# Replicated delta kept in SBUF, one load for each tile, weights in six pieces, and new orders for five engines

## The diff under test

- `delta_rep` has a place for each of the eight tiles of delta instead of two in turn, so no load waits for decays.
- The DRAM copy of delta and of C is laid out such that one transfer with a repeated source loads a tile (four before). Delta is stored for each 128 channels, straight after its softplus.
- The 1e21 marks fall away. The decays are made for all positions but the first one of a direction, into a buffer whose edge columns hold zeros.
- `du` is made for each 128 channels; of `f0`, 1 to 3 are GpSimd's.
- One expansion of B (`f0:diag1`) moves from VectorE to GpSimd, with a copy on ScalarE out of PSUM first.
- The weights of the feed-forward part, four transfers late in SyncE's list, become six; five of them are issued ahead of the first store of delta.
- Of the 40 products with C, VectorE keeps one (eight before).
- The lists of all five engines are new.

```diff
-ON_DVE = (3, 7, 11, 15, 27, 31, ALL_UNITS - 2, ALL_UNITS - 1)
+ON_DVE = (39,)
...
-    "sp": steps("c00 cl00 rep_direct c01 dstore01 rep1 affine dstore02 rep2 c10 rep3 cl01 dstore10 c11 rep4 ffn cl10 rep5 "
-                 "dstore12 rep6 cl11 rep7 rep8 rep9 out0 out1 out2"),
+    "sp": steps("affine ffn1 ffn2 ffn3 ffn0 c00 ffn5 rep_direct dstore01 cl00 dstore02 rep01 dstore03 c01 rep02 cl01 c11 "
+                 "c10 cl11 rep03 dstore11 ffn4 dstore12 dstore10 cl10 dstore13 rep12 rep11 rep10 rep13 out0 out2 out1"),
...
-    "pool": steps("f0:rstd f1:rstd prod0 prod1 prod2 f0:du2 f0:mark2 prod4 prod5 prod6 prod8 prod9 prod10 prod12 prod13 "
-                 "f1:du0 f1:mark0 prod14 f1:du2 f1:mark2 prod16 prod17 prod18 prod19 b0:rstd_a prod20 prod21 prod22 prod23 "
...
+    "pool": steps("f0:rstd w3 f1:rstd f0:du1 f0:du3 f0:du2 f0:diag1 prod0 prod1 prod2 prod3 prod4 prod5 prod6 prod7 f1:du1 "
+                 "f1:du2 f1:du0 prod8 prod9 prod10 prod11 prod12 f1:du3 prod13 prod14 prod15 prod16 prod17 prod18 prod19 "
...
-        REP = sb("delta_rep", [128, NREP, NR, L])
+        REP = sb("delta_rep", [128, SEQS, NQ, NR, L])
-        DA = sb("decays", [128, NDA, NK * L])
+        DA = sb("decays", [128, NDA, NK * L + 1])
...
-            def delta_store(s, g):
-                group = [t for t in GROUPS[s] if t[0] == g][0]
-                q = slice(g, group[-1] + 1)
-                done(sp, "dve" if s == 0 and g < DT else "pool", f"f{s}:mark{g}")
-                sp.dma_start(delta_dram[s, q].rearrange("q p l -> p q l"), DEL[:, s, q, :]).then_inc(delta_out[s][g], 16)
+            def delta_store(s, q):
+                done(sp, "act", f"f{s}:sp{q}")
+                sp.dma_start(delta_dram[s, q].rearrange("c r l -> r c l"),
+                             DEL[:, s, q, :]).then_inc(delta_out[s][q], 16)
...
-            def rep_load(n):
-                s, q, _, _ = TILES[n]
-                group = [g for g in GROUPS[s] if q in g][0]
-                sp.wait_ge(delta_out[s][group[0]], 16)
-                if n >= NREP:
-                    sp.wait_ge(dA_ready, (n - NREP + 1) * NR)
-                for j in range(NJ):
-                    sp.dma_start(REP[DW * j:DW * (j + 1), n % NREP, :, :],
-                                 delta_dram[s, q].rearrange("(r p) l -> p r l", p=DW)) \
-                        .then_inc(rep_in[n % NREP], 16)
+            def rep_load(s, q):
+                sp.wait_ge(delta_out[s][q], 16)
+                rows = delta_dram[s, q].rearrange("(a c) r l -> a c (r l)", a=1).to_broadcast([NJ, DW, NR * L])
+                sp.dma_start(REP[:, s, q, :, :].rearrange("p r l -> p (r l)"), rows).then_inc(rep_in[s][q], 16)
...
-                    load(h1T[:, :, :], w["h1_t"], w_ffn)
-                    load(h2T[:, :, :], w["h2_t"], w_ffn)
+                        of, to = (("h1_t", h1T), ("h2_t", h2T))[(piece - 2) // 2]
+                        half = slice(HT // 2 * (piece % 2), HT // 2 * (piece % 2 + 1))
+                        load(to[:, half, :], w[of][:, half, :], w_ffn)
...
-                nc.gpsimd.memset(DEL[:, s, g[0]:g[-1] + 1, first:first + 1], FAR).then_inc(counts("pool", step), 1)
+                nc.gpsimd.tensor_tensor(DG[:, n, :, :, :].rearrange("p g m t -> p (g m) t"),
+                                        eyes[:, :].rearrange("p (a t) -> p a t", a=1).to_broadcast(by),
+                                        BT[:, n, :].rearrange("p (m a) -> p m a", a=1).to_broadcast(by),
+                                        ALU.mult).then_inc(counts("pool", step), 1)
...
+            nc.gpsimd.memset(DA[:, :, ::L], 0.0).then_inc(edges_ok, 1)
...
+                lo, hi, pitch = l + (d == 0 and not l), l + n - d, L if l else n
+                delta_ = psum("f0:rep_delta")[:, L * u + lo:L * u + hi] if u < NEAR else REP[:, s, q, r, lo:hi]
                 for k in range(NK):
-                    i_ = act_fn(decays(u)[:, n * k:n * (k + 1)], delta_,
+                    i_ = act_fn(DA[:, u % NDA, pitch * k + 1:pitch * k + 1 + hi - lo], delta_,
                                 ACT.Exp, scale=AR[:, NR * q + r, k:k + 1])
```

More of the change, by code:

```diff
@@ L30 @@
 EPS = 1e-5
-LEAST_A = 1e-18
-FAR = 1e21
 NDA = 3
@@ L37 @@
 GT = L // NG
-NREP = 2
 NW = 3
@@ L43 @@
 NTAIL = 5
-GROUPS = (((0,), (1,), (2, 3)), ((0, 1), (2, 3)))
 def steps(text):
@@ L60 @@
 ALL_UNITS = NR * len(TILES)
-ON_DVE = (3, 7, 11, 15, 27, 31, ALL_UNITS - 2, ALL_UNITS - 1)
+ON_DVE = (39,)
 BACKS = ((0, (0, 1)), (1, (0,)), (1, (1,)))
 ORDER = {
-    "pe": steps("f0:xT taps f0:in1 f0:in0 f0:in3 f0:in2 f0:z0 f0:z1 f0:xd0 we f0:dt0 f0:bt1 f0:xd1 f0:dt1 f0:bt0 f0:dut0 "
[9 rows of a table removed]
-    "act": steps("f0:xT tables_exp a_exp tables_silu f0:silu_u1 f0:silu_u0 f0:silu_z1 f0:silu_z0 f0:silu_u3 f0:xd0 "
[12 rows of a table removed]
-    "dve": steps("f0:stats f0:aggr f0:var f0:norm fold tap_cols d_diag f0:conv1 f0:conv0 f0:conv3 f0:conv2 f1:stats f1:aggr "
[12 rows of a table removed]
-    "pool": steps("f0:rstd f1:rstd prod0 prod1 prod2 f0:du2 f0:mark2 prod4 prod5 prod6 prod8 prod9 prod10 prod12 prod13 "
[3 rows of a table removed]
-    "sp": steps("c00 cl00 rep_direct c01 dstore01 rep1 affine dstore02 rep2 c10 rep3 cl01 dstore10 c11 rep4 ffn cl10 rep5 "
-                 "dstore12 rep6 cl11 rep7 rep8 rep9 out0 out1 out2"),
+    "pe": steps("f0:xT taps f0:in0 f0:in1 f0:in2 f0:in3 f0:z0 f0:z1 we f0:xd0 f0:dt0 f0:bt1 f0:xd1 f0:dt1 f1:xT f0:bt0 "
[9 rows of a table added]
+    "act": steps("f0:xT f0:silu_u0 f0:silu_z0 f0:silu_u1 f0:xd0 f0:silu_u2 f0:silu_z1 f0:silu_u3 tables_softplus f0:sp0 "
[12 rows of a table added]
+    "dve": steps("f0:stats f0:aggr f0:var f0:norm fold d_diag tap_cols f0:conv0 f0:conv1 f0:conv2 f0:conv3 f1:stats p12 "
[11 rows of a table added]
+    "pool": steps("f0:rstd w3 f1:rstd f0:du1 f0:du3 f0:du2 f0:diag1 prod0 prod1 prod2 prod3 prod4 prod5 prod6 prod7 f1:du1 "
[4 rows of a table added]
+    "sp": steps("affine ffn1 ffn2 ffn3 ffn0 c00 ffn5 rep_direct dstore01 cl00 dstore02 rep01 dstore03 c01 rep02 cl01 c11 "
+                 "c10 cl11 rep03 dstore11 ffn4 dstore12 dstore10 cl10 dstore13 rep12 rep11 rep10 rep13 out0 out2 out1"),
 }
@@ L179, in readers @@
     return {"in": [("dve", f"{s}:conv{n}")], "z": [("act", f"{s}:silu_z{n}")], "xd": [("act", f"{s}:xd{n}")],
-            "dt": [("act", f"{s}:sp{n}")], "bt": [("dve", f"{s}:diag{n}")],
+            "dt": [("act", f"{s}:sp{n}")], "bt": [("act", step) if step in ORDER["act"] else ("dve", f"{s}:diag{n}")],
             "dut": [("act", step)], "a": [("act", f"{s}:silu{n}")],
@@ L212, in build @@
     ALU, ACT, AX = mybir.AluOpType, mybir.ActivationFunctionType, mybir.AxisListType
-    c_dram = nc.dram_tensor("c_rows", (SEQS, 2, NS, L), f32).ap()
-    delta_dram = nc.dram_tensor("delta_rows", (SEQS, NQ, 128, L), f32).ap()
+    c_dram = nc.dram_tensor("c_rows", (SEQS, 2, NJ, NK, L), f32).ap()
+    delta_dram = nc.dram_tensor("delta_rows", (SEQS, NQ, DW, NR, L), f32).ap()
     x_seq = x.rearrange("s (h p) c -> s p h c", p=128)
@@ L232, in build @@
         PR = sb("prod", [128, 2, NR, NK, L])
+        BT = sb("b_t", [128, 2, NG * NS // 2])
         AR = sb("a_rep", [128, 2 * DT * NR, NK])
@@ L297, in decays @@
         def decays(u):
-            return DA[:, u % NDA, 0:NK * unit(u)[5]]
+            s, q, d, r, l, n = unit(u)
+            if l:
+                return DA[:, u % NDA, 0:NK * L].rearrange("p (k l) -> p k l", l=L)[:, :, 1:1 + n]
+            return DA[:, u % NDA, d:d + NK * n]
         def dbu(u):
@@ L317, in build @@
         w_front, w_comb, w_w3, w_affine, w_ffn = (sem(n) for n in ("w_front", "w_comb", "w_w3", "w_affine", "w_ffn"))
-        const_ok, zeros_ok, picked = sem("const_ok"), sem("zeros_ok"), sem("picked")
+        const_ok, zeros_ok, picked, edges_ok = (sem(n) for n in ("const_ok", "zeros_ok", "picked", "edges_ok"))
         TAKEN = {(e, k): sem(f"{e}_{k}") for e in ("pe", "act", "dve", "pool") for k in STREAMS + ("setup",)}
@@ L326, in build @@
         sums_done, gated = sem("sums_done"), sem("gated")
-        rep_first, rep_in = [sem(f"rep_first{r}") for r in range(NEAR, NR)], [sem(f"rep_in{i}") for i in range(NREP)]
-        delta_out = [{g[0]: sem(f"delta_out{s}_{g[0]}") for g in GROUPS[s]} for s in range(SEQS)]
+        rep_first = [sem(f"rep_first{r}") for r in range(NEAR, NR)]
+        rep_in = [[sem(f"rep_in{s}_{q}") for q in range(NQ)] for s in range(SEQS)]
+        delta_out = [[sem(f"delta_out{s}_{q}") for q in range(NQ)] for s in range(SEQS)]
         c_out = [[sem(f"c_out{s}_{d}") for d in range(2)] for s in range(SEQS)]
@@ L338, in rep_ready @@
         def rep_ready(eng, u):
-            n = u // NR
+            s, q, d, r, l, n = unit(u)
             if u < NEAR:
                 done(eng, "pe", "f0:rep_delta")
-            elif n == 0:
+            elif u < NR:
                 eng.wait_ge(rep_first[u - NEAR], 16 * NJ)
-            elif u % NR == 0:
-                eng.wait_ge(rep_in[n % NREP], 16 * NJ * ((n + 1) // NREP))
+            else:
```

(123 more changed lines are left out.)

## What the kernel has to compute

```python
def _mamba(x, ...):                       # D_INNER 256, D_STATE 16, D_CONV 4, DT_RANK 8
    xi, z = jnp.split(x @ in_w.T, 2, axis=-1)
    u = silu(causal_conv(xi, conv_w) + conv_b)
    dt, Bm, Cm = split(u @ xproj_w.T)     # 8, 16, 16
    delta = softplus(dt @ dt_w.T + dt_b)
    dA = exp(einsum('bld,dn->bldn', delta, -exp(Alog)))
    dBu = einsum('bld,bln,bld->bldn', delta, Bm, u)
    h = a * h + b                         # for each l: a = dA[l], b = dBu[l]
    ys = einsum('bdn,bn->bd', h, c)       # c = Cm[l]
    return (ys + u * Dp) * silu(z) @ out_w.T

out = concat([mamba_fw(n(x)) + n(x), flip(mamba_bw(flip(n(x))) + flip(n(x)))]) @ proj_w.T + proj_b
x = x + layernorm(layernorm(out) * ln_w + ln_b)
h = silu(w1(n(x))) * w2(n(x))             # 128 -> 512
x = x + layernorm(w3(gelu(h2(gelu(h1(h))))))
```

## Where the time went without the edit

| | before |
|---|---|
| time, median of 3 | 194.92 us |
| profiled execution, its own time | 195.58 us |
| its span, slowest core | 193.7 us (cores: 187.6 to 193.7) |
| mean granted TensorE clock, that core | 0.908 |
| TensorE matmuls busy | 148.7 us (77%) |
| VectorE busy | 143.0 us (74%) |
| ScalarE busy | 114.8 us (59%) |
| GpSimd busy | 80.0 us (41%) |

### One profiled run, no edit

How to read it: one execution, slowest core, us unless ns; L and a number is a source line. 1 busy time by engine, 2 the same in 40 slices (tenths; PEclk the granted TensorE clock), 3 DMA queues, 4 the chain that set the end, 5 groups by cost and what they waited for, 6 DMA issues and landing times.

```text
span 193.7 us, 7767 instructions; the slowest of 8 cores (187.6 to 193.7 us)
## 1 busy us (share of the span) xinstructions
PE 148.7 (77%) x3390; PEld 114.0 (59%) x3390; DVE 143.0 (74%) x228; ACT 114.8 (59%) x259; POOL 80.0 (41%) x73
## 2 busy tenths in 40 slices
PE   7768888659698744997202978184999999999991
PEld 7455665437474531685101756162758788899991
DVE  2799798958999899978204699999998985443005
ACT  2647691895996890129007976892999830493150
POOL 6000149033530999900019978419463922201002
PEclk9969999988999995799955699759999999999998
DMA  4661424403234000469983903003000000000000
GB/s 77 137 129 33 112 61 114 40 8 116 50 109 118 3 7 0 117 146 307 232 184 109 222 10 113 3 0 113 3 3 0 3 3 0 0 5 29 0 3 27
DMA packets 13091, 13.32 MB, mean 69 GB/s; under 512 B 2224, under 2 KB 12280, under 8 KB 12800
## 3 DMA queue, kind: packets, MB, share of 16 engines
q1 hardware_dynamic: 13056, 12.81, 27.1%
HBM read 11.29 MB, written 1.25 MB: 65 GB/s over the span
## 4 chain that ended last, share of the span: by engine, by line
PE 31%; DVE 22%; issue 19%; ACT 11%; SPq 7%; DMA 6%; POOL 2%; DVEq 0%; ACTq 0%; POOLq 0%
DVE prod L833 12%; PE bank L1030 9%; ACT decays L619 6%; DVE normed L675 4%; ACT L540 4%; PE dbu L893 3%; DMA z_t<-in_in_t_dram 3%; SPq L356 3%; SPq L394 3%; PE dbu L1030 3%; DMA delta_rows<-delta 3%; PE y L912 2%; DVE prod L826 2%; PE bank L1036 1%; PE bank L1000 1%
## 5 line engine op out<-in xcount | busy, mean ns | idle before, releaser
L833 DVE TENSOR_TENSOR_SCAN prod<-decays,dbu 128x1024 f32<-128x1024 f32 (+1 forms) x32 | 63.3, 2006 | 17.5 <-ACT decays L619 14.6
L517 POOL TENSOR_TENSOR prod<-prod,c_rep 128x1024 f32<-128x1024 f32 (+1 forms) x32 | 60.9, 1915 | 29.9 <-DVE prod L833 15.7
L619 ACT ACTIVATE decays<-delta_rep,a_rep 128x256 f32<-128x256 f32 (+1 forms) x152 | 56.3, 452 | 23.4 <-issue 15.9
L893 PE MATMUL dbu<-b_on_diagonals,du_t 64*32 64x128 f32 x2048 | 42.0, 289 | 25.8 <-DVE prod L833 17.2
L893 PEld LDWEIGHTS dbu<-b_on_diagonals,du_t 64*32 64x32 f32 x2048 | 30.3, 111 | 37.9 <-DVE prod L833 28.1
L453 POOL TENSOR_TENSOR rstd<-var_eps,minus_half 128x1 f32<-128x1 f32 (+1 forms) x14 | 8.6, 616 | 53.9 <-DVE var_eps L668 53.9
L540 ACT ACT_TABLE_LOAD x21 | 26.9, 1283 | 1.1 <-PEq L1092 0.7
L912 PE MATMUL y<-prod,fold 128*32 128x256 f32 (+1 forms) x320 | 18.3, 377 | 3.5 <-DVE prod L840 3.4
L912 PEld LDWEIGHTS y<-prod,fold 128*32 128x32 f32 x320 | 10.7, 123 | 10.2 <-DVE prod L840 4.8
L826 DVE TENSOR_TENSOR_SCAN prod<-decays,state_between_stretches,dbu 128x128 f32<-128x128 f32 x32 | 12.4, 456 | 0.9 <-ACT decays L619 0.9
L590 ACT ACTIVATE du_t<-bank 128x512 f32<-128x512 f32 x8 | 4.8, 594 | 13.7 <-PE bank L990 13.7
(11 more groups left out here) (108 smaller groups left out, 197.8 us busy)
## 6 DMA issues: line engine op xcount, KB each, us to landing
delta_rep<-delta_rows SPq DMA_DIRECT2D x36, 128.0 KB, 2.7
c_rep<-c_rows SPq DMA_DIRECT2D x16, 128.0 KB, 3.7
h_t<-in_h_t_dram SPq DMA_DIRECT2D x2, 1024.0 KB, 11.7
w_t<-in_w_t_dram SPq DMA_DIRECT2D x3, 256.0 KB, 5.0
delta_rows<-delta SPq DMA_DIRECT2D x3, 256.0 KB, 3.0
x_tok<-in_x_dram SPq DMA_DIRECT2D x2, 128.0 KB, 3.1
in_t<-in_in_t_dram SPq DMA_DIRECT2D x2, 128.0 KB, 3.5
z_t<-in_in_t_dram SPq DMA_DIRECT2D x1, 256.0 KB, 5.9
```

The costliest lines, as they stand in the source:

```text
L517: nc.gpsimd.tensor_tensor(state(u), state(u), CR[:, s, d, :, l:l + n], ALU.mult).then_inc(pool_prod_ready, 1)
L619: i_ = act_fn(decays(u)[:, n * k:n * (k + 1)], delta_, ACT.Exp, scale=AR[:, NR * q + r, k:k + 1])
L833: nc.vector.tensor_tensor_scan(h_, a_, b_, 0.0, ALU.mult, ALU.add).then_inc(scan_done, 1)
L893: i_ = mm(o, DUT[rows, q, g, DW * r:DW * (r + 1)], DG[rows, d, g, j:NS // 2:NJ, :], start=True, stop=True)
```

## On the chip

Slower: a run takes 2.6% more time than it did.

The changed kernel takes 199.99 us (median of 4 runs, 199.49 to 200.13) against 194.79 us for the kernel before: ratio 1.0262, 95% interval 1.0192 to 1.0333. It is slower by about 5 us, where 13 us less had been forecast; the interval lies above 1, and whether the loss is over 2% it leaves open.

A forecast was written before the change was run, and what follows sets the result against it. It took the scan stretch, about 24 to 152 us, as the bound, its costliest gap at the passage to the second sequence. 194.9 - 11.3 - 3 + 1 = 181.6 us; predicted 181 us, range 174 to 188 us.

The forecast's parts named there:

- So I take out the 11.3 us gap whole.: Passage to the second sequence: the 11.29 us gap before a decay, after the store of delta, goes entirely.
- a tile comes by one issue instead of four: Loads in SyncE's queue: fewer issues per tile, one of the reasons given for removing the 11.3 us gap.
- I credit 3 us of the 10.5.: Scan stretch: VectorE sheds seven products, about 10.5 of 11.8 us, of which 3 us count as kernel time saved.
- the 97 to 99 us that were forecast: GpSimd's busy time, up from 80 us through added products and one expansion of B, still fitting in the scan stretch.
- the strongest way to a slower kernel: GpSimd's 39 products become what everything waits for and early weights delay first loads: 195.6 us; no separate chance given.
- The first scan may come about 1 us later.: Start of the scan stretch: about 1 us lost, because more of both sequences' front is laid ahead.
- the sum of 181.6 us: Whole kernel: 194.9 us less 11.3 for the gap, less 3 for VectorE, plus 1 for the first scan.
- The early 1.5 MB of weights hold up the first loads: Kernel start: early weights delay first loads, costing 1 us in the 195.6 us case; no separate chance given.
- stays as it is: TensorE's tail from 155 us on: no change expected.

## Afterwards

### Why the prediction was wrong

The main cause of the measured outcome is that each load of replicated delta and of C became one transfer with a leading (outermost) dimension of 4, and such a transfer keeps four of the sixteen DMA engines busy (25.9% of 16 from 70 to 98 us, at 106 GB/s). Eleven loads of 512 KB then fill the queue almost without a break from 30 to 101 us. With the loads issued as four transfers of 32 partitions again, and every other part of the change kept, the kernel took 185.66 us instead of 199.99 us, while the kernel before took 196.15 and 194.79 us beside them. With the narrow transfers alone put into the kernel before, it took 228.96 us, against 199.75 us for the same kernel with four transfers.

- **The gap at the passage to the second sequence: "So I take out the 11.3 us gap whole."** This is the step that failed. The prediction counted issues, buffers and orders, and took the transfer time as given: "a tile comes by one issue instead of four". What limits a load here is not its issue (0.43 us before) but how many engines carry it. The gap did not go; it became 15.7 us on every core, the wait for the third of the last four narrow loads. With the loads in four transfers each it is 3.2 us at most, so the buffers and the orders did what the step says of them. The trace before the change could have warned: four transfers of 128 KB landed in 2.7 us each, overlapping, and with the large weights the DMA moved 312 GB/s with all engines busy (86 to 92 us). Four of sixteen engines at that rate would be 78 GB/s (an estimate); 106 GB/s was measured.
- **VectorE gives up seven products: "I credit 3 us of the 10.5."** The work moved as said, with two sizes off. The one product that VectorE kept is a half one of 0.7 us, so it gave up 11.1 us of 11.8. And 1.9 us for a product on GpSimd is a mean over whole and half units; a whole one takes 2.4 us, and the seven added 14.6 us instead of 13. VectorE's busy time fell by 8.9 us in all. GpSimd came to 97.3 us, inside the 97 to 99 us that were forecast. It did not become the limit, as the strongest way to a slower kernel that the prediction named had it: its products wait 17.9 us for scans. With narrow loads the freed time of VectorE turned into waiting for decays (scans idle 30.1 us instead of 17.5). With the loads in four transfers the scans idle 11.6 us, and from the start of the first scan to that of the last it takes 115.0 us, against 131.9 us before. No run separates the 3 us in this from the rest.
- **"The first scan may come about 1 us later."** Mis-sized: it comes 3.7 to 8.4 us after the 24.5 us of before, over the cores. The early weights are not the whole of it, since with the weights moved behind all loads the first scan is still at 28.0 to 29.6 us. A large part is a wait that the prediction did not have: in that kernel the first decays wait 2.4 to 2.6 us on every core for VectorE's negation of A, which stands until GpSimd's new expansion of B has ended (the last part tells this). Up to 3.3 us more on some cores came with the early weights. Taking the measured ratio 0.9492 of the kernel with four transfers, which is 184.9 us at 194.79, the sum of 181.6 us would have been missed by 3.3 us. That is about the size of this term; that it is this term is not shown.
- **"The early 1.5 MB of weights hold up the first loads", the other half of that way to a slower kernel.** (The five pieces ahead of the first store of delta are 2.0 MB; 1.5 MB stand ahead of the first store of C.) They were no loss for the whole: moving them behind all loads gave 201.81 us with narrow transfers (ratio 1.0311, against 1.0262), and with four transfers it cost 3 us (0.9657 against 0.9492).
- **The tail on TensorE "stays as it is".** It did: from the start of the last scan to the end of the span are 36.8 us, against 37.3 us before.

### What to carry to other kernels

Merging several transfers into one saves issues of half a microsecond, and here it cost 40 to 60% of the bandwidth (106 GB/s, against 170 to 270 in the peaks of the same loads in four transfers). Look at the leading dimension of both sides, of stores as well as loads, and where a broadcast or a new layout puts a 4 there, keep the transfers apart. In a profile the narrow transfers were seen as a DMA share that stays flat at a quarter, with the small stores behind them taking 10 to 15 us. And when a change removes a wait in a queue, cost what the queue carries anew, since a later load still has to pass everything ahead of it.

### What the runs showed of the hardware that was not expected

- One of VectorE's small instructions, the negation of A (128x64), takes 0.19 us in the kernel before and 2.48 us in the changed one. In the timeline it ends with the expansion of B that now runs on GpSimd:

```profile
22.14 3.62 POOL L464 TENSOR_TENSOR b_on_diagonals<-two_small_idents,b_t 128x2048 f32<-128x2048 f32 x1
...
23.32 2.48 DVE L791 TENSOR_SCALAR a_rep<-a_rep 128x64 f32<-128x64 f32 x1
```

  GpSimd ends at 25.76 us and VectorE at 25.80; on another core it is 26.82 and 26.88. With the loads in four transfers, where GpSimd starts 2.3 us later, it is 28.10 and 28.15 us. The Trainium skill, "SBUF — State Buffer", states in "SBUF: two separate sides" that a two-port operation of VectorE and a GpSimd operation exclude one another, and that the later one "fully blocks". The trace agrees in all these places: about 2.3 us of waiting, on each of the eight cores. With the loads in four transfers the first decays wait 2.6 us for this instruction, ahead of the first scan. No run took the expansion away from GpSimd in the changed kernel.
- Four engines moved more each than sixteen did: 106 GB/s on 4.1 engines is 26 GB/s for each. In the kernel before, with all 16 busy from 86 to 92 us and the large weights in the queue, 312 GB/s is 20 GB/s for each.
- TensorE can stand for its own code. Where each load was one transfer of 128 rows and the DMA was at its densest, it had 14 gaps of over 3 us, up to 9.0 us long, for which the profile names no releaser, and each ended 1.3 to 1.6 us after a packet of the instruction queue had landed. The Trainium skill, "Runtime: NRT & Kernel Launch", in "Instruction fetch mechanics", states that each engine fetches its code in blocks of 16 KiB through a DMA queue of its own. The trace agrees for TensorE: the page of the profile has an instruction queue with 27 packets and 0.44 MB, 16 KB each. In the changed kernel it carries none from 84.5 to 102.0 us, while TensorE stands from 85.0 to 99.4 us. That the fetches were late because data stood ahead of them is not shown by any run here.
